# Four of six down-weight loads issued in the query projections of the second sequence

### What is the reference?

```python
q, k = elu(x @ Wq.T) + 1, elu(x @ Wk.T) + 1        # 16 heads of 64
v = x @ Wv.T
KV = jnp.einsum('bshd,bshe->bhde', k, v)
out = jnp.einsum('bshd,bhde->bshe', q, KV) / (q . k.sum(axis=1) + 1e-6)
x = layernorm(x + out.reshape(B, S, D) @ Wo.T)
gate = x @ (w_gate / 127).T ; up = x @ (w_up / 127).T
h = silu(gate) * up
return layernorm(x + h @ (w_down / 127).T)
```

### What was edited?

`down_load(0)` to `down_load(3)` are issued by GpSimd in steps 9, 11, 13 and 15 of the last part of the projections, ahead of that step's `query_z`. `down_load(4)` and `down_load(5)` are issued ahead of pairs 0 and 2 of the first pass, where before six loads were issued ahead of pairs 0, 2, 4, 6, 8 and 10. Sizes, destinations and the waits in `down_load` are the same.

```diff
@@ gpsimd_program, last part of the projections
                 if i in WO_B_LOAD:
                     S.wait_ge(p, "k_proj", NCH - 1)
                     wo_slab(1, WO_B_LOAD[i])
+                if i in (9, 11, 13, 15):
+                    down_load((i - 9) // 2)
                 query_z(SCH + i - 1)
                 if i > 1:
                     query_norm(p, SCH + i - 2)
@@
             for P in range(NPASS):
                 for pair in range(NPAIR):
-                    if P == 0 and pair % 2 == 0:
-                        down_load(pair // 2)
+                    if P == 0 and pair in (0, 2):
+                        down_load(4 + pair // 2)
                     if pair > 0:
                         ff_h12(P, pair - 1)
```

### Where does the old version spend its time?

The page is one execution under the profiler, slowest core; times in us unless marked ns, Lnnn a source line. Parts: engine busy times, 40 slices in busy tenths (PEclk is TensorE's granted clock), DMA queues, the critical chain, the costliest instruction groups (busy, mean ns, idle before and its releaser), DMA issues.

```text
span 1433.0 us, 21006 instructions; the slowest of 8 cores (1423.6 to 1433.0 us)
## 1 busy us (share of the span) xinstructions
PE 1388.5 (97%) x6568; PEld 632.5 (44%) x6568; DVE 720.5 (50%) x1162; ACT 572.0 (40%) x860; POOL 385.1 (27%) x328
## 2 busy tenths in 40 slices
PE   5999999999979999999999999999999999999997
PEld 1444444444434444444444444444444444444443
DVE  0224677768786556224566532356663234566311
ACT  1534455555753332445322345443323453322233
POOL 3523454535773332000122200012221001222100
PEclk9999999999999999999999999999999999999999
DMA  9959999986938676744344374434436544444011
GB/s 136 146 83 199 200 208 229 223 169 178 198 104 207 170 201 191 188 111 139 119 155 154 126 206 111 115 140 148 150 140 193 125 109 140 155 154 155 16 44 59
DMA packets 118988, 214.75 MB, mean 150 GB/s; under 512 B 72928, under 2 KB 73184, under 8 KB 117344
## 3 DMA queue, kind: packets, MB, share of 16 engines
q1 hardware_dynamic: 95520, 146.30, 32.9%
q0 software_dynamic: 15296, 37.76, 17.7%
q10 hardware_dynamic: 8064, 29.36, 6.4%
HBM read 182.98 MB, written 51.38 MB: 164 GB/s over the span
## 4 chain that ended last, share of the span: by engine, by line
PE 85%; DMA 7%; DVE 3%; issue 2%; POOL 1%; ACT 1%; SPq 0%; DVEq 0%; ACTq 0%; POOLq 0%
PE ps L441 37%; PE ps L466 21%; PE ps L332 19%; PE ps L389 7%; DMA gu_ring<-gus 3%; DMA q_in<-qs 2%; DMA wk<-wk_t 1%; PE ps L346 1%; DVE zr L538 1%; DVE q_tm L529 0%; POOL zq_ext L1005 0%; POOL q_tm L516 0%; DMA qs<-q_tm 0%; DVE tsum L622 0%; ACT neg L791 0%
## 5 line engine op out<-in xcount | busy, mean ns | idle before, releaser
L441 PE MATMUL ps<-ln1T,gu_ring 128*128 128x512 bf16 x1536 | 348.6, 379 | 3.2 <-DMA gu_ring<-gus 2.7
L466 PE MATMUL ps<-wd,h 128*128 128x512 bf16 x1536 | 335.1, 379 | 0.0
L441 PE MATMUL ps<-tsum,gu_ring 128*128 128x512 bf16 x1152 | 264.5, 379 | 0.4 <-DVE q_tm L529 0.4
L1014 POOL TENSOR_TENSOR h<-tmp_u,silu 128x512 bf16<-128x512 f32 x48 | 55.5, 1155 | 683.4 <-DVE h L685 365.1
L441 PEld LDWEIGHTS ps<-ln1T,gu_ring 128*128 128x128 bf16 x1536 | 149.8, 98 | 185.9 <-issue 6.9
L466 PEld LDWEIGHTS ps<-wd,h 128*128 128x128 bf16 x1536 | 150.3, 98 | 181.2
L441 PEld LDWEIGHTS ps<-tsum,gu_ring 128*128 128x128 bf16 x1152 | 112.6, 98 | 136.6 <-issue 1.1
L598 DVE SCALAR_TENSOR_TENSOR dres<-ps,ln_bf 128x1024 f32<-128x1024 f32 x32 | 39.2, 1225 | 214.2 <-PE ps L466 214.2
L332 PE MATMUL ps<-wq,xT 128*128 128x512 bf16 x512 | 117.2, 383 | 10.8 <-DVE q_tm L529 9.2
L874 ACT ACTIVATE silu<-ps 128x512 bf16<-128x512 f32 x48 | 28.7, 597 | 238.3 <-PE ps L441 238.2
L332 PE MATMUL ps<-wv,xT 128*128 128x512 bf16 x512 | 115.6, 379 | 0.0
(11 more groups left out here) (108 smaller groups left out, 1539.5 us busy)
## 6 DMA issues: line engine op xcount, KB each, us to landing
gu_ring<-gus SPq DMA_DIRECT2D x92, 896.0 KB, 6.0
gus<-gu_ring SPq DMA_DIRECT2D x24, 896.0 KB, 8.8
out<-dres ACTq DMA_DIRECT2D x32, 512.0 KB, 2.7
gu_ring<-gu POOLq DMA_DIRECT2D x48, 256.0 KB, 8.5
x_f<-x ACTq DMA_DIRECT2D x24, 512.0 KB, 4.1
xT<-xt POOLq DMA_DIRECT2D x6, 1024.0 KB, 17.2
wd<-wdi POOLq DMA_DIRECT2D x6, 1024.0 KB, 13.8
kvwo_r<-kvwo SPq DMA_DIRECT2D x3, 1792.0 KB, 7.5
```

Of the source, the lines that this page charges most:

```text
L441: mm = t.matmul(gu_banks[b][mat], gu_ring[:, slot, block * 512 + j * 128: block * 512 + (j + 1) * 128], t_of[operand][:, j, :], start=(fir ...
L466: mm = t.matmul(bank[:, hl * 512:(hl + 1) * 512], h[:, m, k * 128:(k + 1) * 128], wd[:, m, hl * 512:(hl + 1) * 512], start=(m == 0), stop= ...
L1014: S.then_inc(p.tensor_tensor(h[:, 2 * pair + 1, 512:1024], tmp_u[:, C22, :], silu[:, 1, :], ALU.mult), "h22", (P, pair))
```

### What were the times without the change?

| | |
|---|---|
| time, median of 3 runs | 1432.31 us (1431.28 to 1434.22) |
| profiled execution, time / span of its slowest core | 1435.05 / 1433.0 us |
| spans of the 8 cores | 1423.6 to 1433.0 us |
| PE busy | 1388.5 us, 97% of the span |
| DVE, ACT, POOL busy | 720.5, 572.0, 385.1 us |
| mean granted TensorE clock, 8 cores | 0.994 to 0.998 |
| DMA traffic | mean 150 GB/s over the span |

### What was predicted before the run?

The prediction took TensorE to bound the passes, with GpSimd gapless from 418 us. Its terms, -1.0 + 0.6 + 1.0 + 1.4 = +2.0 us, gave 1434.3 us, range 1430.4 to 1439.5 us; chances: faster 0.09, same 0.50, slower 0.41.

### What happened to the run time?

New time over old: 1.0100, so slower.

The changed kernel takes 1447.0 us (median) against 1433.15 us for the kernel before, which was run again beside it: a ratio of 1.0100, with a 95% interval of 1.0084 to 1.0117, so 1.0% slower. Forecast were 1434.3 us and a range up to 1439.5 us. All times from here on are medians of fast executions, without those in which a die ran at a lower clock or the whole took over 1.5% longer than the fastest.

The account below looks back on a forecast made before the run.

Parts of the forecast that it names:

- 1.4 us for the last query stores and the first ring wait: End of projections: step-15 load still in flight when pair 0's load and the first ring load start; estimated +1.4 us.
- the lighter first pass: First pass after about 470 us: four loads removed, giving back at most 1.36 us of TensorE idle time; counted -1.0 us.
- the first wait, which the prediction had kept: First pass: the first wait for a weight ring slot stays, because the load at pair 0 stays; no gain counted.
- GpSimd's fourth issue: GpSimd's gapless stretch from 418 us: the fourth added load issue moves the last normalizations and first pass by 0.6 us.
- the last transpose: Transpose issued at 406.16 us, with step 11's load in flight: estimated 1.0 us delay on VectorE and TensorE behind it.
- the three earlier issues: GpSimd in the projections: the first three added issues, 0.59 us each, fit into gaps such as 1.96 us before 418.09.
- The strongest way to the other side: Early transfers fit whole into idle DMA time, leaving only removed waits and lighter first pass: 1431.0 us, still within 0.2%.
- its slow side: Upper part of the range: transposes at the end of the projections delayed by several us each, giving 1439 us.

### Why was the prediction wrong?

**The main cause.** A down-weight load issued in step 15 lies in the DMA engines when the query store of chunk 29 is issued. That store took 8.5 us instead of 2.1 us. The store of chunk 31 waits for it on the same semaphore, is issued 4.6 us later than before, behind the next load (that of pair 0), and took 10.0 us instead of 2.5 us. VectorE's first product of the feed-forward (`h11` of pair 0) waited for this store, 11.4 us instead of 1.2 us. TensorE stopped for 9.9 us and then ran at the lower clock level, which cost another 2.9 us. These are figures of core 3; all eight cores show the stop, with 6.2 to 10.2 us. With the load of step 15 alone moved back into the first pass, the stop was gone and the kernel took 1434.1 us, against 1432.6 us for the kernel before beside it (ratio 1.0025, interval 0.9991 to 1.006). With that load alone moved early, the stop was 10.2 us and the kernel took 1442.53 us (1.0064). With the four loads early but `h11` waiting only for the stores whose memory `h` takes over, the stop was 0.2 us and the kernel took 1436.2 us (1.0037).

**The step that failed: 1.4 us for the last query stores and the first ring wait.** The prediction named the overlap of the step-15 load with the last stores and sized it by how much two loads overlap each other. In place of 1.4 us the trace shows 9.9 us of stop and 2.9 us of clock. Three things were left out:

- A store of 256 KB beside a load of 1 MB does not become a little slower; it lands about when the load does. On core 3 the five query stores that were issued 6 us or more ahead of the end of a load landed 0.4 to 1.7 us after it. Others differ: two issued 0.2 us behind the issue of a load landed in 2.9 and 3.2 us, one issued 3.1 us ahead of a load's end landed 3.2 us after it, and one issued 0.2 us ahead of it took 6.2 us.
- The last stores hang one on the other. A delay of store 29 moves the issue of store 31 from 432.0 to 436.6 us, from just ahead of a load's packets to just behind them. With the four early loads but none at pair 0, store 31 landed in 2.3 us, TensorE stopped 2.1 us, and the kernel took 1439.0 us.
- A stop of this length costs clock. The granted clock was 0.50 after the 9.9 us, the lower of the two levels; with the stop of 2.1 us it stayed at 1.00.

**What held.** At most 1.36 us of TensorE's idle time between 475 and 525 us was to be had from the lighter first pass, and 1.0 us was counted; all but 0.09 us of it is gone. Core 3 lost 2.3 us less at the weight ring, part of it at the first wait, which the prediction had kept; after a 9.9 us stop the ring weights were there in time. GpSimd's fourth issue was to cost 0.6 us and the last transpose 1.0 us. The token sum waited 2.0 us for the transpose. `zq_ext`, GpSimd's multiplication of chunk 29, began 1.2 us later (419.29 for 418.09 us) and that of chunk 31 1.8 us later (427.79 for 425.97 us): 1.2 us from the transpose and 0.6 us from the issue, near the forecast 1.6 us together. Of the three earlier issues the one of step 13 did not fall into a gap: the next multiplication began 0.7 us later, and the gap of 2.83 us before `zq_ext` took that up.

**The strongest way to the other side**, transfers that fit whole into idle DMA time, did not come about. DMA time was idle: from 415 to 430 us the DMA share before was 0.28. That the engines have time on average says nothing about a store that has to be through in 2 us.

**The range** ended at 1439.5 us because its slow side was built on transposes delayed by several us each. That was not the main cause, but it was too small as well: in the profiled execution cores 4 and 5 waited 15.1 and 33.5 us for transposes, with early loads of 19.6 and 31.4 us in flight. One execution does not show that the loads bring this about. The wait of `h11` for the stores was already in the trace of before, with 1.15 us and nothing to spare: any delay of the stores had to show there one for one.

**Open.** Core 3 lost 12.0 us of span, the medians differ by 13.9 us. Moving the step-15 load alone explains 0.64 of 1.00 per cent. The rest belongs to the three other early loads or to how they add to it; with those three alone the interval includes both nothing and 0.6 per cent. The single times point at rare late cores. Of the 15 executions with three or four early loads and no long stop of TensorE (the step-15 load put back, or `h11` waiting only for the stores under `h`), three had one core at 1441.3 to 1450.9 us, while no core of the kernel before was over 1433.2 us in 16. Delayed transposes as on cores 4 and 5 would fit, but none of the three has a trace.

### What carries over to other kernels?

Before moving a large load into a stretch with free DMA time, list the small transfers issued while it is in flight, and look which of them has an engine waiting for it with no slack; count such a transfer as landing when the load lands, and follow the transfers that may only be issued after it. Read the spread of the cores too, and not the median alone. A wait on a buffer's release should name the last transfer that touches that buffer: here a wait for two later stores, of memory that the waiting product does not use, turned slow stores into 9.9 us of TensorE time.

### What did the runs show of the hardware?

While a big load moves its packets, the small stores issued behind it hardly move any. The packets by queue on core 3 from 425 to 434 us, first before, then after the change (q0 carries GpSimd's loads, q1 SyncE's transfers; packets, MB, share of the engines' time):

```profile
q1 hardware_dynamic: 576, 1.05, 31.0%
```

```profile
q0 software_dynamic: 130, 1.05, 84.1%
q1 hardware_dynamic: 102, 0.19, 6.2%
```

Before, the stores move 1.05 MB in this stretch; after, they move 0.19 of 1.24 MB, in packets of about 2 KB beside the load's of about 8 KB. Two shorter stretches of the changed kernel, 426 to 430 us and 434 to 436 us:

```profile
q0 software_dynamic: 54, 0.44, 93.0%
```

```profile
q1 hardware_dynamic: 404, 0.73, 101.3%
q0 software_dynamic: 14, 0.00, 0.4%
```

From 426 to 430 us the stores move nothing, though a store of `wo_b` had been in flight since 424.13 us and store 29 since 427.96 us. When the load lands, at 435.0 us, they go through in a burst. Core 7 shows the same from 425 to 429 us, with 51 packets against 1. The Trainium skill, "DMA: Bandwidth & Descriptors", section "Queues, rings and completion order", says that each DMA engine takes turns between its queues, a packet at a time. The trace does not show such turns here, with 54 packets against none; why the stores' packets come so late is not shown. The same page of the Trainium skill, section "Issuing engines are not separate DMA queues", says that transfers issued by different engines end up on the same 16 DMA engines and interleave. The trace agrees that they are not independent: a load issued by GpSimd took a store issued by SyncE from 2.1 to 8.5 us.

The first fence of this section also shows no packet of q0 before 434 us, though GpSimd issued the load of pair 0 at 431.86 us. Over 2 us pass before its first packet, and in that gap the last store of the kernel before, issued at 432.0 us, went through in 2.5 us.
